# Graph layers on one core: additions between gathers, relation matmuls by row group, filling gathers

**Profiler page.** The page is one execution under the profiler, slowest core; times in us unless marked ns, Lnnn a source line. Parts: engine busy times, 40 slices in busy tenths (PEclk is TensorE's granted clock), DMA queues, the critical chain, the costliest instruction groups (busy, mean ns, idle before and its releaser), DMA issues. The chain is left out here.

```text
span 9594.7 us, 160825 instructions
## 1 busy us (share of the span) xinstructions
PE 6387.0 (67%) x38290; PEld 5129.4 (53%) x38291; DVE 5242.8 (55%) x13802; ACT 2538.4 (26%) x6808; POOL 6714.0 (70%) x7976
## 2 busy tenths in 40 slices
PE   4977777777756776767765444444445777777777
PEld 3756666666635555555554433333333556665554
DVE  4257777777766666666666322222222566666666
ACT  1333434344344444444443300000001211111111
POOL 0157777777638888888887477777775577777773
PEclk9977777777775555555555655555555687778788
DMA  3333333333312222222221122222222333333332
GB/s 106 153 110 104 100 100 99 99 99 99 96 43 47 47 47 47 47 48 47 47 47 45 46 53 53 53 53 53 53 53 45 93 107 107 106 106 106 106 106 70
DMA packets 379649, 731.23 MB, mean 76 GB/s; under 512 B 169771, under 2 KB 219234, under 8 KB 373127
## 3 DMA queue, kind: packets, MB, share of 16 engines
q0 software_dynamic: 251264, 621.88, 24.7%
q1 hardware_dynamic: 100762, 97.56, 3.1%
q10 hardware_dynamic: 27500, 10.39, 0.4%
HBM read 652.50 MB, written 76.88 MB: 76 GB/s over the span
## 5 line engine op out<-in xcount | busy, mean ns | idle before, releaser
L465 POOL DMA_INDIRECT edges_rows<-kv_typed,edges_idx_r x1568 | 1509.8, 963 | 630.6 <-issue 454.0
L465 POOL DMA_INDIRECT edges_rows<-conv_rows,edges_idx_r x1568 | 1494.5, 953 | 542.2 <-issue 465.6
L465 POOL DMA_INDIRECT edges_rows<-kv_rows,edges_idx_r x1568 | 1485.7, 948 | 508.5 <-issue 410.0
L465 POOL DMA_INDIRECT edges_rows<-gat_rows,edges_idx_r x1568 | 1548.2, 987 | 268.9 <-issue 263.0
L629 PE MATMUL edges_ps_sum<-edges_wv,edges_pick 128*128 128x132 f32 x7040 | 1622.0, 401 | 6.3 <-DVE sums L829 6.3
L1025 PE MATMUL edges_ps_sum<-edges_rows,edges_pick 128*128 x3520 | 877.8, 431 | 1121.8 <-POOLq L475 1056.3
L629 PEld LDWEIGHTS edges_ps_sum<-edges_wv,edges_pick 128*128 128x128 f32 x7040 | 1385.7, 289 | 226.9 <-issue 220.7
L1025 PEld LDWEIGHTS edges_ps_sum<-edges_rows,edges_pick 128*128 128x128 f32 x3520 | 766.4, 323 | 1233.2 <-issue 1233.2
L1122 PE MATMUL edges_ps_q<-q,edges_pick_t 128*128 x3520 | 658.6, 345 | 500.1 <-DVE edges_prod L1185 498.1
L1045 DVE TENSOR_TENSOR sums<-sums,edges_ps_sum 128x129 f32 x440 | 127.7, 290 | 1574.4 <-PE edges_ps_sum L1025 1574.4
L814 DVE TENSOR_TENSOR edges_wv<-edges_rows,edges_wv 128x512 f32<-128x512 f32 x880 | 613.2, 697 | 626.9 <-POOLq L475 353.8
(11 more groups left out here) (345 smaller groups left out, 11222.8 us busy)
## 6 DMA issues: line engine op xcount, KB each, us to landing
kv_typed<-l0pre_out SPq DMA_DIRECT2D x49, 1024.0 KB
edges_rows<-kv_typed,edges_idx_r POOLq DMA_INDIRECT x1568
edges_rows<-gat_rows,edges_idx_r POOLq DMA_INDIRECT x1568
edges_rows<-conv_rows,edges_idx_r POOLq DMA_INDIRECT x1568
edges_rows<-kv_rows,edges_idx_r POOLq DMA_INDIRECT x1568
edges_feat_r<-visit_features ACTq DMA_DIRECT2D x660, 10.0 KB
kv_rows<-l3pre_kv SPq DMA_DIRECT2D x7, 896.0 KB
edges_flag_r<-visit_flags ACTq DMA_DIRECT2D x220, 16.0 KB
```

Source lines behind the costliest of these rows:

```text
L465: pool.indirect_dma_start(rows[:, k, g * width:(g + 1) * width], None, table, bass.IndirectOffsetOnAxis(ap=idx_r[:, k, g:g + 1], axis=0)). ...
```

**Old kernel.**

- median of 3 runs: 9613.92 us
- profiled execution, own time: 9596.42 us
- its span: 9594.7 us
- busy: PE / DVE / ACT / POOL: 67% / 55% / 26% / 70%
- granted TensorE clock, mean: 0.663
- l0pre, roughly: 150 to 510 us
- edges0, roughly: 580 to 2690 us
- edges1, roughly: 2820 to 5210 us
- edges2, roughly: 5300 to 7350 us
- edges3, roughly: 7480 to 9480 us

**Reference program.**

```python
# layer 0: 4 heads of 32, 8 relations, 4 node types
for r in range(R):
    sel = (etype == r)[:, None, None].astype(x.dtype)
    kw = kw + sel * jnp.einsum('ehd,hdf->ehf', k_e, rel_att[:, r])
    msg = msg + sel * jnp.einsum('ehd,hdf->ehf', v_e, rel_msg[:, r])
a = (kw * q_e).sum(-1) * rel_pri.T[etype] / sqrt_d        # softmax over the edges of a node
agg = segment_sum(msg * att[..., None], dst)
# layer 1: attention; edges also from each node to itself
alpha = leaky_relu(a_src[src] + a_dst[dst], 0.2)          # softmax over the edges of a node
out = segment_sum(xh[src] * alpha[:, :, None], dst)
# layer 2: convolution            agg = segment_sum(h[src], dst)
# layer 3: clipped attention      segment_sum(V[src] * exp(clip(score, -5, 5)), dst)
```

**Patch.** It removes the additions between gathers, so that edges1 fetches as the other passes do; it issues no gathers for the group of filling and only three for the last group with edges; and it keeps the relation matrices as 32x32 blocks, one head to each quarter of the partitions, with eight matmuls of 32 rows and 256 columns for a tile in place of four of 128 rows and 512 columns. VectorE then copies out heads 0 and 1, ScalarE heads 2 and 3.

```diff
+LAST = -(-(E - (NG - 1) * GE) // P)
-PAUSE = 56
 def fetch(...):
-    if pause is not None:
-        nc.gpsimd.memset(pause, 0.0).then_inc(paused, 1)
     def body(j, k, it):
+        if isinstance(j, int) and j >= NG:
+            return
...
-        for g in range(G):
+        for g in range(LAST if isinstance(j, int) and j == NG - 1 else G):
             pool.indirect_dma_start(rows[:, k, g * width:(g + 1) * width], None, table, ...)
...
-            if pause is not None:
-                pool.wait_ge(paused, j * G + (g + 1))
-                nc.gpsimd.tensor_tensor(pause, pause, pause, ALU.add).then_inc(paused, 1)
...
-    pool.wait_ge(rows_in[SLOTS - 1], NGP // SLOTS * 64)
-    pool.sem_inc(rows_ready, 1)
+    pool.wait_ge(rows_in[(NG - 1) % SLOTS], (NG - 1) // SLOTS * 64 + LAST * 16)
+    pool.sem_inc(rows_ready, NGP - NG + 1)

 def typed_tables(...):
-        rel = p.sb("rel", [P, 2, R, D])
-        pri = p.sb("pri", [P, 4, R])
+        rel = p.sb("rel", [P, 2, R, 32])
+        pri = p.sb("pri", [P, R])
-        ps_rel = [p.ps(f"ps_rel{j}", [P, 4, D]) for j in range(4)]
+        ps_rel = [p.ps(f"ps_rel{hh}", [P, 2, R, 32]) for hh in range(4)]
...                                                             # TensorE
                     for i in range(2):
-                        for half in range(2):
-                            mm = nc.tensor.matmul(ps_rel[2 * i + half][:], kv_t[:, s, i, :], rel[:, i, 4 * half:4 * half + 4, :],
-                                                  start=True, stop=True)
-                    mm.then_inc(rel_made, 1)
+                        for hh in range(4):
+                            head = slice(32 * hh, 32 * hh + 32)
+                            nc.tensor.matmul(ps_rel[hh][:, i], kv_t[head, s, i, :], rel[head, i], start=True, stop=True).then_inc(rel_made, 1)
...                                                             # ScalarE
-                    for half in range(2):
-                        ins = nc.scalar.activation(out[:, s, 4 * half:4 * half + 4, 1, :], ps_rel[2 + half][:], ACT.Copy)
+                    for hh in (2, 3):
+                        ins = nc.scalar.activation(out[:, s, :, :, 32 * hh:32 * hh + 32], ps_rel[hh][:].rearrange("p i r f -> p r i f"), ACT.Copy)
...                                                             # VectorE
-                nc.vector.memset(rel[:], 0.0).then_inc(zeroed, 1)
-                for r in range(R):
-                    block_r = rel[:, 0, r, :].rearrange("p (h f) -> p h f", f=32)
-                    ins = nc.vector.tensor_tensor(block_r, block_r, bcast(pri[:, :, r], [P, 4, 32]), ALU.mult)
+                nc.vector.tensor_tensor(rel[:, 0], rel[:, 0], bcast(pri[:], [P, R, 32]), ALU.mult).then_inc(scaled, 1)
...
-                    for half in range(2):
-                        ins = nc.vector.tensor_copy(out[:, s, 4 * half:4 * half + 4, 0, :], ps_rel[half][:])
+                    for hh in (0, 1):
+                        ins = nc.vector.tensor_copy(out[:, s, :, :, 32 * hh:32 * hh + 32], ps_rel[hh][:].rearrange("p i r f -> p r i f"))
```

More of the change, by code:

```diff
@@ L446, in supply, with fetch @@
             load(it * SLOTS + n * HALF, n)
-def fetch(nc, pool, res, rows, table, width, idx_r, idx_in, rows_in, rows_ready, used, slot_free, pause, paused):
-    if pause is not None:
-        nc.gpsimd.memset(pause, 0.0).then_inc(paused, 1)
+def fetch(nc, pool, res, rows, table, width, idx_r, idx_in, rows_in, rows_ready, used, slot_free):
     visits = []
     def body(j, k, it):
+        if isinstance(j, int) and j >= NG:
+            return
         if k % HALF == 0:
@@ L476, in fetch, with softmax_pass @@
     groups(pool, body)
-    pool.wait_ge(rows_in[SLOTS - 1], NGP // SLOTS * 64)
-    pool.sem_inc(rows_ready, 1)
-def softmax_pass(nc, name, c, dram, res, table, idx, width, dot, acc, q, hist=None, spare=None, pauses=True):
+    pool.wait_ge(rows_in[(NG - 1) % SLOTS], (NG - 1) // SLOTS * 64 + LAST * 16)
+    pool.sem_inc(rows_ready, NGP - NG + 1)
+def softmax_pass(nc, name, c, dram, res, table, idx, width, dot, acc, q, hist=None, spare=None):
     heads, hd, hw, aw = 4, 32, 33, 132
@@ L489, in softmax_pass @@
         idx_r = p.sb("idx_r", [P, SLOTS, G], I32)
-        pause, paused = (p.sb("pause", [P, PAUSE])[:], p.sem("paused")) if pauses else (None, None)
         feat_r = p.sb("feat_r", [5, 3, 2, GE], BF16)
@@ L549, in _ @@
             def _(pool):
-                fetch(nc, pool, res, rows, table, width, idx_r, idx_in, rows_in, rows_ready, wv_done, slot_free, pause, paused)
+                fetch(nc, pool, res, rows, table, width, idx_r, idx_in, rows_in, rows_ready, wv_done, slot_free)
             @block.tensor
@@ L1007, in _ @@
             def _(pool):
-                fetch(nc, pool, res, rows, table, aw, idx_r, idx_in, rows_in, rows_ready, sum_done, slot_free, None, None)
+                fetch(nc, pool, res, rows, table, aw, idx_r, idx_in, rows_in, rows_ready, sum_done, slot_free)
             @block.tensor
@@ L1090, in _ @@
             def _(pool):
-                fetch(nc, pool, res, rows, table, width, idx_r, idx_in, rows_in, rows_ready, wv_done, slot_free, None, None)
+                fetch(nc, pool, res, rows, table, width, idx_r, idx_in, rows_in, rows_ready, wv_done, slot_free)
             @block.tensor
@@ L1326, in typed_tables @@
         ps_kv, ps_qp = p.ps("ps_kv", [P, 2, 256]), p.ps("ps_qp", [P, 2, 256])
-        ps_rel = [p.ps(f"ps_rel{j}", [P, 4, D]) for j in range(4)]
-        loaded, zeroed, scaled, rel_in, steps, kv_made, kv_copied, rel_made, rel_k, rel_v, q_taken, pre_taken = (
-            p.sem(n) for n in ("loaded", "zeroed", "scaled", "rel_in", "steps", "kv_made", "kv_copied", "rel_made",
+        ps_rel = [p.ps(f"ps_rel{hh}", [P, 2, R, 32]) for hh in range(4)]
+        loaded, scaled, rel_in, steps, kv_made, kv_copied, rel_made, rel_k, rel_v, q_taken, pre_taken = (
+            p.sem(n) for n in ("loaded", "scaled", "rel_in", "steps", "kv_made", "kv_copied", "rel_made",
                                "rel_k", "rel_v", "q_taken", "pre_taken"))
@@ L1340, in _ @@
                 sp.dma_start(skip[:], row_of(w["L0_gnn_skip"])).then_inc(gates_in, 16)
-                sp.dma_start(pri[:].rearrange("p h r -> p (h r)"), row_of(w["L0_gnn_rel_pri"].rearrange("h r -> (h r)"))).then_inc(loaded, 16)
-                sp.wait_ge(zeroed, 1)
                 for hh in range(4):
+                    head = slice(32 * hh, 32 * hh + 32)
+                    sp.dma_start(pri[head, :], w["L0_gnn_rel_pri"][hh:hh + 1, :].broadcast_to([32, R])).then_inc(rel_in, 16)
                     for i, name in enumerate(("L0_gnn_rel_att", "L0_gnn_rel_msg")):
-                        sp.dma_start(rel[32 * hh:32 * hh + 32, i, :, 32 * hh:32 * hh + 32],
-                                     w[name][hh].rearrange("r d f -> d r f")).then_inc(rel_in, 16)
+                        sp.dma_start(rel[head, i], w[name][hh].rearrange("r d f -> d r f")).then_inc(rel_in, 16)
                 def store(t, s, turn):
@@ L1364, in _ @@
             def _(pe):
-                pe.wait_ge(loaded, 80)
+                pe.wait_ge(loaded, 64)
                 pe.wait_ge(scaled, 1)
@@ L1403, in body @@
                     if known(t, 2):
-                        act.wait_ge(rel_made, t - 1)
+                        act.wait_ge(rel_made, (t - 1) * 8)
                     nc.scalar.activation(kv_t[:, s], ps_kv[:, :, 0:P], ACT.Copy).then_inc(kv_copied, 1)
@@ L1410, in body @@
                     nc.scalar.activation(tile(q, t), ps_qp[:, 0, 0:D], ACT.Copy).then_inc(q_taken, 1)
-                    act.wait_ge(rel_made, t + 1)
-                    for half in range(2):
-                        ins = nc.scalar.activation(out[:, s, 4 * half:4 * half + 4, 1, :], ps_rel[2 + half][:], ACT.Copy)
+                    act.wait_ge(rel_made, (t + 1) * 8)
+                    for hh in (2, 3):
+                        ins = nc.scalar.activation(out[:, s, :, :, 32 * hh:32 * hh + 32], ps_rel[hh][:].rearrange("p i r f -> p r i f"), ACT.Copy)
                     ins.then_inc(rel_v, 1)
@@ L1419, in _ @@
                 link = Chain(dve, steps)
-                nc.vector.memset(rel[:], 0.0).then_inc(zeroed, 1)
-                dve.wait_ge(loaded, 80)
+                dve.wait_ge(rel_in, 192)
                 link(nc.vector.tensor_scalar(pri[:], pri[:], float(1.0 / np.sqrt(32.0)), None, ALU.mult))
-                dve.wait_ge(rel_in, 128)
-                for r in range(R):
-                    block_r = rel[:, 0, r, :].rearrange("p (h f) -> p h f", f=32)
-                    ins = nc.vector.tensor_tensor(block_r, block_r, bcast(pri[:, :, r], [P, 4, 32]), ALU.mult)
-                ins.then_inc(scaled, 1)
+                nc.vector.tensor_tensor(rel[:, 0], rel[:, 0], bcast(pri[:], [P, R, 32]), ALU.mult).then_inc(scaled, 1)
                 dve.wait_ge(gated, 1)
@@ L1435, in body @@
                 def body(t, s, turn):
-                    dve.wait_ge(rel_made, t + 1)
```

(7 more changed lines are left out.)

**After the run.** Faster: a run takes 3.6% less time than it did.

The changed kernel takes 9264.24 us (median of 3 runs, 9254.25 to 9271.07) against 9613.92 us: a ratio of 0.9635, 95% interval 0.9613 to 0.9657. The profiled execution has a span of 9262.5 us, 332.2 us less than the 9594.7 us of before.

The account below looks back on a forecast made before the run. The prediction took GpSimd to bound the second edge pass and TensorE the typed tables. From 9614 us it subtracted 310, 90 and 8 us, giving 9206, and predicted 9205 us, between 9120 and 9330.

Parts of the forecast that it names:

- the typed tables: Stage bound by TensorE, 49 tiles: 132 us saved if the row groups overlap, counted as 90 us; without overlap nothing.
- GpSimd paced the second pass: Second edge pass, gathers from gat_rows: GpSimd sets the pace, 1.487 us per gather and addition, busy share 87%.
- Only a part of each addition is gained: Second edge pass: removing an addition does not give its 326 ns, since an issue gap it partly covered comes back.
- The second pass would run at 1.29 us a gather and save 310 us: Second edge pass, 1568 gathers: 1.487 us falls to 1.29; bounds 230 us saved (at 1.34) and 370 (at 1.25).
- The clock might rise a little: TensorE in the second edge pass: granted clock of 0.50 may rise a little with denser work; no size given.
- The relation matmuls fall from 3.60 to about 0.9 us a tile, and the store and the copies take a part back: Typed tables: overlapping row groups save 132 us over 49 tiles; megabyte store and copies may reduce this to 90 us.
- The filling gathers, 8 us: Edge passes: one filling gather in each is waited for (1.25 us), the extra group's four hardly; together some 8 us.
- The strongest way to be slower: VectorE-TensorE chain keeps second pass at 1.487 us, no row-group overlap, copies cost 0.5 us a tile: 9630 us; slower 0.02.

**Why the prediction was right, and which term was off.**

The main cause first. The kernel became 350 us faster (9613.92 to 9264.24 us) mostly because an addition of 326 ns stood behind each of the 1568 gathers of the second edge pass, on the one engine, GpSimd, that paced that pass. With the additions alone left out of the old kernel it took 9387.28 us, 223 us less. The second cause is the relation matmuls: the old kernel with these alone on four row groups (quarters of 32 partitions) took 9514.49 us, 96 us less. Both stages were bound by the engine that the change relieved, which the profile before had shown.

**The forecast.** It said 9205 us, in a range of 9120 to 9330. The measured 9264.24 us lies 59 us above the point and inside the range. The second pass saved 84 us less than its term, the typed tables 19 us more; that the sum stayed inside owes something to the width of the range.

**GpSimd paced the second pass: right, but only until the change.** The old waits had it: GpSimd waited for no other engine, and of VectorE's idle time 142 us in 1000 were put down to rows. VectorE was close behind, though: counted from the end of the register instructions in its own queue it waited for rows only 53 us in 1000.

**Only a part of each addition is gained: right.** Behind a bare gather an issue gap of 0.30 us comes back, which the addition had covered:

```profile
3700.79 0.95 POOL L464 DMA_INDIRECT edges_rows<-gat_rows,edges_idx_r  x1 [0.30 <-issue]
```

So GpSimd could have gone from 1.487 to 1.25 us a gather; 226 / 1568 = 0.14 us a gather were gained.

**The second pass would run at 1.29 us a gather and save 310 us: this is the term that was off.** It ran at (4818.8 - 2717.1) / 1562 = 1.346 us and saved 226 us, just outside the 230 to 370 us I had set as bounds. I took the new pace from what other passes reach at the gathers, and counted VectorE at 147 us of 200 as room enough. But the pass was about to change its bound, from GpSimd to VectorE. With half of this pass's gathers left out as well the changed kernel took 9258.95 us, as if nothing had been removed; with half of the gathers and VectorE's one-hots left out (1.04 us of each visit's 4.85), 8953.75 us; with half of the gathers and TensorE's count matmuls left out instead, 9254.33 us, though these took only 0.14 us a visit from TensorE. So VectorE sets the pace at 1000 / 206 = 4.85 us a visit (a visit is one group of 512 edges with one tile of destinations), at a busy share of only 63%. Of each visit 127 / 41.2 = 3.1 us are its work (127 us in a window of 200 us with 41.2 visits) and (195 + 68) / 206 = 1.3 us are gaps that the profile puts down to no other engine; the remaining 0.4 us are short gaps and gaps that it puts down to GpSimd or ScalarE. Busy shares leave them out, but they are VectorE's own time. The trace shows what fills them: of 262 us of such gaps in 1000, 209 us are covered by instructions of VectorE's own queue that load or compute registers, 142 us of this by loads of the next visit's seat from a table in SBUF, 948 ns each in the median. A stretch of VectorE's timeline after shows the gaps, at the first instruction behind each load (in brackets: idle before):

```profile
3710.47 0.62 DVE L796 TENSOR_TENSOR edges_edge<-edges_rows,edges_prod 128x16 f32<-128x16 f32 x4 [1.54 <-issue]
...
3713.14 0.69 DVE L809 TENSOR_TENSOR edges_wv<-edges_rows,edges_wv 128x512 f32<-128x512 f32 x1 [1.68 <-issue]
```

No run took the register loads away, so what the pass would gain without them is not measured.

**The clock might rise a little: it did not.** The granted clock of the second pass is 0.50 (1.2 GHz) before and after. That seems not to have mattered here, since TensorE does not pace the pass after the change.

**The relation matmuls fall from 3.60 to about 0.9 us a tile, and the store and the copies take a part back: half right.** They fell to 1.15 us and the tile from 7.38 to 5.18 us. The row groups do overlap: before, eight passes of 512 columns took 3.60 us; now sixteen passes of 256 columns, as many columns in all, take 1.15 us, while eight passes of 256 columns over all 128 rows still take 1.89 us. The store and the copies took nothing back, as TensorE stayed busy all the time; the rest of the tile's matmuls became 0.25 us longer (3.78 to 4.03 us). So 49 tiles gave 49 x 2.20 = 108 us, not the 90 us counted. The Trainium skill, "TensorEngine Tiling (Array Packing)", section "Key Properties", says that tiles of the array can execute their weight loads and matmuls in parallel, and its section "PSUM Bottleneck" that the copies out of PSUM may become the limit after a fourfold gain. The trace agrees with the first (3.60 / 1.15 = 3.1 times); the second did not happen here, where ScalarE and VectorE were 46% and 35% busy in 200 to 400 us.

**The filling gathers, 8 us:** not shown. With each of the two other parts alone the stretches of the traces sum to 329.6 of 332.2 us, the medians to 319 of 350 us; the other passes moved by -7 to +3 us in the trace.

**The strongest way to be slower** (the pass keeps its pace, no overlap, dearer copies) failed at each of its steps: the pass and the overlap as above, and a copy of 512 columns took 686 ns on VectorE against 687 ns before, 595 ns on ScalarE against 594 ns.

**What to carry to other kernels.**

When an engine is relieved, the new pace is not that of the next busiest engine but of the next longest queue: add to each engine's work the gaps that its own queue fills, here with register loads. Look for these loads also in gaps that the profile puts down to another engine. Here VectorE at 63% busy was the bound and TensorE at 77% was not. To find which, leave work out on one engine at a time, with the first bound already out of the way, and read from the trace how much each trial really took away. And if a matmul's operand is block-diagonal, keep only the blocks and put each on its own row group.

**What the runs showed of the hardware that was not expected.**

The additions also cost VectorE time. In edges1 (3800 to 4800 us) the one-hot of 196 columns and the fading of sums took this long before:

```profile
L914 DVE TENSOR_TENSOR edges_hi_hot<-iota_bf,edges_src_hi 128x196 bf16<-128x196 bf16 x189 | 80.3, 425 | 0.0
L823 DVE TENSOR_TENSOR sums<-sums,edges_fade 128x132 f32 x188 | 67.7, 360 | 0.0
```

and, with only the additions removed (3600 to 4600 us):

```profile
L914 DVE TENSOR_TENSOR edges_hi_hot<-iota_bf,edges_src_hi 128x196 bf16<-128x196 bf16 x205 | 74.8, 365 | 0.0
L823 DVE TENSOR_TENSOR sums<-sums,edges_fade 128x132 f32 x206 | 59.4, 288 | 0.0
```

That is 60 and 72 ns less for operations with two inputs from SBUF, while the addition of sums, which has one input in PSUM, stayed at 292 ns. The Trainium skill, "SBUF — State Buffer", section "SBUF: two separate sides", says that VectorE with two SBUF inputs and a GpSimd operation that reads SBUF exclude each other from a shared port; the trace agrees. From 2900 to 5100 us before, the fading of sums took 373 ns where it overlapped an addition and 288 ns where it did not (360 and 52 times), and the addition of sums with its input in PSUM 292 ns either way. The effect was smaller for the weighting of rows, which also has two inputs in SBUF: 718 and 693 ns. Gathers did much less: half of them left out changed the same one-hot from 371 to 358 ns.

So the additions held the second pass in two ways. A visit took 5.32 us before (188 in 1000 us) and 4.85 us after. As an estimate from these rows, 53 / 188 = 0.28 us of the 0.47 us were waits for rows, and most of the rest is VectorE's own work, whose busy time a visit fell from 3.29 to 3.08 us (123.8 us in 200 with 37.6 visits; 126.7 us with 41.1 visits when only the additions were removed). No run separates the two.

TensorE's clock does not follow its busy share. In the second pass with half of the gathers and VectorE's one-hots left out it was 88% busy at a granted clock of 0.50; in the first pass of the old kernel it is 77% busy at 0.78. What makes the difference was not tried.
